# Graph attention and routed experts: the constants' block joined to the routing block, loads and weight preparation reordered

## What was changed

One block less, other places for loads and weight preparation.

The constants are now made inside the routing block, on the same engines, without a block boundary between. Their waits are split: the attention constants wait for four loads, the first logits for the router's two. VectorE makes mask, attention vectors and columns in iteration -2. TensorE transposes the columns and does all bias products in iteration -2 instead of -1, 0 and 1. The queue of SyncE now carries the adjacency and attention rows, one token group, W1, one token group, half of W2, one group, the other half, and the rest; the queue of ScalarE carries token group 0, the graph weight, the vectors, and the router. The weights' high parts move from iterations 0 to 2 to -2 to 1, and the low parts from 1 to 3 to -1 to 2; W1 and W2 have passes of their own.

```diff
-            BIASES = {0: range(0, E // 2), 1: range(E // 2, E)}
-            WEIGHTS = {0: range(0, 3), 1: range(3, 6), 2: range(6, E)}
+            HIGHS1 = {-2: range(0, E // 2), -1: range(E // 2, E)}
+            HIGHS2 = {0: range(0, E // 2), 1: range(E // 2, E)}
+            LOWS1 = {-1: range(0, E // 2), 0: range(E // 2, E)}
+            LOWS2 = {1: range(0, E // 2), 2: range(E // 2, E)}
...
+            def dve_fixed(dve):
+                dve.wait_ge(small_in, 64)
+                nc.vector.tensor_scalar(mask[:], adjs[:], 0.0, MASKED, ALU.is_equal, ALU.mult)
...
+                nc.vector.tensor_copy(identb[:], ident[:]).then_inc(fixed_ok, 1)
...
             def pe_front(pe, j, h):
                 pe.wait_ge(xnT_ok, 2 * j + h + 1)
+                if j == 0 and h == 0:
+                    pe.wait_ge(fixed_ok, 3)
...
-                if i == -1:
+                if i == -2:
                     pe_columns(pe)
-                for e in BIASES.get(i, ()):
-                    pe_bias(pe, e)
+                    for e in range(E):
+                        pe_bias(pe, e)
...  (ScalarE's iteration)
                 if has(i):
                     act_exp(act, i, 1)
+                for e in HIGHS1.get(i, ()):
+                    act_highs1(act, e)
+                for e in HIGHS2.get(i, ()):
+                    act_highs2(act, e)
                 if has(i + 1):
                     act_relu(act, i + 1, 0)
...
-                for e in WEIGHTS.get(i, ()):
-                    act_weights(act, e)
...  (VectorE's iteration)
-                if i == -1:
+                if i == -2:
+                    dve_fixed(dve)
                     dve_columns(dve)
...
-                for e in WEIGHTS.get(i - 1, ()):
-                    streams.append(dve_lows(dve, e))
+                streams.append(dve_lows1(dve, LOWS1.get(i, ())))
+                streams.append(dve_lows2(dve, LOWS2.get(i, ())))
...  (SyncE's queue)
-                    for o in range(1, 4):
-                        load_x(sp, o)
-                    sp.dma_start(vecs[0:B2, :], ...)   # and three more
+                    sp.dma_start(adjs[:], adj).then_inc(small_in, 16)
+                    for k in range(2):
+                        sp.dma_start(arow[:, k, :], ...).then_inc(small_in, 16)
+                    load_x(sp, 1)
                     for n in range(E // 2):
                         e = slice(2 * n, 2 * n + 2)
                         sp.dma_start(raw1[:, e, :], ...).then_inc(raw1_in[n], 16)
-                    load_x(sp, 4)
-                    for e in range(E):
-                        sp.dma_start(raw2[:, e, :], ...).then_inc(raw2_in[e // 2], 16)
-                    for o in range(5, TOKR):
+                    for k in range(2):
+                        load_x(sp, 2 + k)
+                        for e in range(k * E // 2, (k + 1) * E // 2):
+                            sp.dma_start(raw2[:, e, :], ...).then_inc(raw2_in[e // 2], 16)
+                    for o in range(4, TOKR):
                         load_x(sp, o)
...  (ScalarE's queue)
+                    load_x(act, 0)
+                    act.dma_start(gw[:], gnn_w).then_inc(small_in, 16)
+                    act.dma_start(vecs[0:B2, :], ...)   # and three more
+                    act.dma_start(wrs[:], wr).then_inc(router_in, 16)
+                    act.dma_start(brs[:], br.partition_broadcast(P)).then_inc(router_in, 16)
```

More of the change, by code:

```diff
@@ L164, in sb, with ps @@
                 return ctx.enter_context(nc.sbuf_tensor(name, shape, dt))
+            def ps(name, shape):
+                return ctx.enter_context(nc.psum_tensor(name, shape, F32))
             def sem(name):
@@ L170, in moe_kernel @@
             arow = sb("arow", [P, 2, D])
-            prod = sb("prod", [P, 2, D])
+            prod = sb("prod", [P, D])
             acol = sb("acol", [P, 2])
             small_in = sem("small_in")
+            router_in = sem("router_in")
             fills = sem("fills")
             iotas = sem("iotas")
+            zeros_ok = sem("zeros_ok")
             acols = sem("acols")
[L178 to L236, removed]
@@ L239, in moe_kernel @@
[L239 to L247, removed]
+            fixed_ok = sem("fixed_ok")
             xn = sb("xn", [P, OCT, D])
@@ L404, in pe_logits @@
                     pe.wait_ge(xhT_ok, 2 * j + h + 1)
+                    if h == 0 and j == 0:
+                        pe.wait_ge(router_in, 32)
                     if h == 0 and j >= 1:
@@ L723, in dve_choose @@
                 dve.wait_ge(lg_read, j + 1)
+                if j == 0:
+                    dve.wait_ge(router_in, 32)
                 chain.mark(nc.vector.tensor_tensor(lg[:], lg[:], each(brs[:]), ALU.add))
@@ L887, in pe_bias, with act_highs1 @@
                 mm.then_inc(b1_ps, 1)
-            def act_weights(act, e):
+            def act_highs1(act, e):
                 act.wait_ge(cols_ok, 1)
@@ L893, in act_weights, with act_highs2 @@
                                      scale=cols[:, LG + e:LG + e + 1]).then_inc(high1, 1)
+            def act_highs2(act, e):
                 act.wait_ge(raw2_in[e // 2], 32)
                 nc.scalar.copy(w2s[:, e, 0, :], raw2[:, e, :]).then_inc(high2, 1)
+            def dve_fixed(dve):
+                dve.wait_ge(small_in, 64)
+                nc.vector.tensor_scalar(mask[:], adjs[:], 0.0, MASKED, ALU.is_equal, ALU.mult)
+                for k in range(2):
+                    nc.vector.tensor_tensor_reduce(out=prod[:], in0=gw[:], in1=arow[:, k, :], scale=1.0,
+                                                   scalar=0.0, op0=ALU.mult, op1=ALU.add,
+                                                   accum_out=acol[:, k:k + 1]).then_inc(acols, 1)
+                    dve.wait_ge(acols, k + 1)
+                for k, to in enumerate((a1rep, a2rep)):
+                    nc.vector.tensor_scalar(to[:], acol[:, k:k + 1].to_broadcast([P, P]), SLOPE, None,
+                                            ALU.mult).then_inc(fixed_ok, 1)
+                nc.vector.tensor_copy(identb[:], ident[:]).then_inc(fixed_ok, 1)
             def dve_columns(dve):
@@ L908, in dve_bias, with dve_lows1, dve_lows2 @@
                 dve.wait_ge(bias_ok, 2)
[L910 to L919, removed]
-            BIASES = {0: range(0, E // 2), 1: range(E // 2, E)}
-            WEIGHTS = {0: range(0, 3), 1: range(3, 6), 2: range(6, E)}
+            def dve_lows1(dve, experts):
+                for e in experts:
+                    dve.wait_ge(high1, e + 1)
+                    dve.wait_ge(b1_ps, e + 1)
+                    nc.vector.scalar_tensor_tensor(w1s[:, e, 1, :], raw1[:, e, :], cols[:, LG + e:LG + e + 1],
+                                                   w1s[:, e, 0, :].bitcast(F32), ALU.mult, ALU.subtract
+                                                   ).then_inc(low1, 1)
+                    yield True
+            def dve_lows2(dve, experts):
+                for e in experts:
+                    dve.wait_ge(high2, e + 1)
+                    nc.vector.tensor_tensor(w2s[:, e, 1, :], raw2[:, e, :], w2s[:, e, 0, :].bitcast(F32),
+                                            ALU.subtract).then_inc(low2, 1)
+                    yield True
+            HIGHS1 = {-2: range(0, E // 2), -1: range(E // 2, E)}
+            HIGHS2 = {0: range(0, E // 2), 1: range(E // 2, E)}
+            LOWS1 = {-1: range(0, E // 2), 0: range(E // 2, E)}
+            LOWS2 = {1: range(0, E // 2), 2: range(E // 2, E)}
             def has(j):
@@ L1013, in _ @@
                 def _(sp):
-                    for o in range(1, 4):
-                        load_x(sp, o)
-                    sp.dma_start(vecs[0:B2, :], b1.rearrange("e (c p) -> (e c) p", p=P)).then_inc(vecs_in, 16)
-                    sp.dma_start(vecs[B2:LG, :], b2).then_inc(vecs_in, 16)
-                    sp.dma_start(vecs[LG:LB, :], ln_g).then_inc(vecs_in, 16)
-                    sp.dma_start(vecs[LB:NV, :], ln_b).then_inc(vecs_in, 16)
+                    sp.dma_start(adjs[:], adj).then_inc(small_in, 16)
+                    for k in range(2):
+                        a_k = gnn_a[k * D:(k + 1) * D, :].rearrange("d o -> (d o)")
+                        sp.dma_start(arow[:, k, :], a_k.partition_broadcast(P)).then_inc(small_in, 16)
+                    load_x(sp, 1)
                     for n in range(E // 2):
@@ L1022, in _ @@
                         sp.dma_start(raw1[:, e, :], w1[e].rearrange("e d h -> d e h")).then_inc(raw1_in[n], 16)
-                    load_x(sp, 4)
-                    for e in range(E):
-                        sp.dma_start(raw2[:, e, :].rearrange("p (c d) -> p c d", d=D),
-                                     w2[e].rearrange("(c p) d -> p c d", p=P)).then_inc(raw2_in[e // 2], 16)
-                    for o in range(5, TOKR):
+                    for k in range(2):
+                        load_x(sp, 2 + k)
+                        for e in range(k * E // 2, (k + 1) * E // 2):
```

(34 more changed lines are left out.)

## The program it belongs to

```python
# x: (128 graphs, 128 nodes, 128), adj: (128, 128), 8 experts, hidden 512, top 2
def gnn(h, adj, W, a):
    Wh = h @ W
    e = leaky_relu((Wh @ a[:128])[:, :, None] + (Wh @ a[128:])[:, None, :], 0.2)
    e = where(adj == 0, -inf, e)
    return softmax(e) @ Wh

def ffn(x, Wr, br, ln_g, ln_b, W1, b1, W2, b2):       # per token
    top_p, top_idx = top_k(softmax(x @ Wr + br), 2)
    xn = layernorm(x)
    y[e] = gelu((xn * ln_g[e] + ln_b[e]) @ W1[e] + b1[e]) @ W2[e] + b2[e]
    return sum over the two chosen e of weight * y[e]

x = x + gnn(layernorm(x), adj, W, a)
x = x + ffn(layernorm(x), ...)
```

## The kernel as it stood

| | |
|---|---|
| time before, median of 3 | 846.68 us (846.26 to 847.96) |
| profiled execution: its time, its span | 846.75 us, 844.8 us |
| mean granted clock of TensorE | 0.931 of full speed |
| TensorE, VectorE, ScalarE, GpSimd busy | 86%, 79%, 70%, 52% |
| HBM read, written | 53.19 MB, 55.57 MB |
| first expert-tile load issued | at 315.39 us |

### Its profile

How to read it: one execution, slowest core, us unless ns; L and a number is a source line. 1 busy time by engine, 2 the same in 40 slices (tenths; PEclk the granted TensorE clock), 3 DMA queues, 4 the chain that set the end, 5 groups by cost and what they waited for, 6 DMA issues and landing times.

```text
span 844.8 us, 19401 instructions
## 1 busy us (share of the span) xinstructions
PE 730.2 (86%) x4145; PEld 609.2 (72%) x4145; DVE 666.1 (79%) x2519; ACT 594.1 (70%) x1268; POOL 437.9 (52%) x462
## 2 busy tenths in 40 slices
PE   1699889898988408899999999999999999999990
PEld 1588778787877406678888888777888888888870
DVE  3587899999989755778888888787878887887870
ACT  2577798989887106677777777777777777777750
POOL 0000455655556740556666666656566666666663
PEclk9787799999999557999999999999999999999995
DMA  7700233431212295768665775797675645454420
GB/s 224 189 26 27 77 127 102 151 104 71 83 65 85 96 316 150 239 198 259 196 200 184 254 261 185 243 305 239 220 234 166 208 149 198 135 192 138 120 66 18
DMA packets 98784, 137.29 MB, mean 163 GB/s; under 512 B 11349, under 2 KB 79503, under 8 KB 98720
## 3 DMA queue, kind: packets, MB, share of 16 engines
q1 hardware_dynamic: 78944, 93.60, 36.1%
q0 software_dynamic: 18304, 42.39, 14.3%
q10 hardware_dynamic: 1472, 0.60, 0.3%
HBM read 53.19 MB, written 55.57 MB: 129 GB/s over the span
## 4 chain that ended last, share of the span: by engine, by line
PE 48%; DMA 4%; issue 3%; SPq 3%; DVE 2%; POOL 2%; ACT 0%; POOLq 0%; DVEq 0%; ACTq 0%
PE ps_l L1136 21%; PE ps_l L1148 20%; PE ps_x L1125 4%; PE ps_y L1157 3%; DMA xs<-first_rows 2%; POOL out L1223 1%; DMA second_rows<-xs 1%; DVE hs L1205 1%; DMA xs<-second_rows 1%; SPq L1252 0%; DVE hs L1197 0%; DVE xs L1215 0%; SPq L1253 0%; SPq L1236 0%; SPq L114 0%
## 5 line engine op out<-in xcount | busy, mean ns | idle before, releaser
L1136 PE MATMUL ps_l<-xT,w1c 128*128 128x512 f32 x912 | 245.0, 404 | 1.8 <-DVE xT L1190 1.5
L1148 PE MATMUL ps_l<-hs,w2c 128*128 128x512 f32 x912 | 229.4, 400 | 0.0
L1229 POOL DMA_INDIRECT second_rows<-xs x152 | 153.8, 1012 | 130.9 <-DVE xs L1215 93.6
L1205 DVE TENSOR_TENSOR hs<-hf,hs 128x512 fp32r<-128x512 f32 x304 | 211.3, 700 | 10.9 <-ACT hs L1177 2.1
L120 POOL DMA_INDIRECT first_rows<-stage x128 | 125.2, 978 | 170.5 <-DVE stage L794 130.2
L1170 ACT ACTIVATE hf<-ps_l,bias 128x512 f32<-128x512 f32 x304 | 195.3, 689 | 22.5 <-issue 8.3
L1223 POOL DMA_INDIRECT out<-xs x152 | 154.6, 1017 | 87.9 <-DVE xs L1215 50.5
L1136 PEld LDWEIGHTS ps_l<-xT,w1c 128*128 128x128 f32 x912 | 167.1, 190 | 36.4 <-issue 2.6
L1148 PEld LDWEIGHTS ps_l<-hs,w2c 128*128 128x128 f32 x912 | 165.8, 188 | 32.8
L1197 DVE CAST hs<-hf 128x512 fp32r<-128x512 f32 x152 | 76.8, 505 | 80.9 <-ACT hf L1170 79.8
L1183 ACT ACTIVATE yT<-ps_l,bias 128x512 f32<-128x512 f32 x76 | 52.4, 690 | 101.5 <-PE ps_l L1148 101.5
(11 more groups left out here) (151 smaller groups left out, 1017.8 us busy)
## 6 DMA issues: line engine op xcount, KB each, us to landing
xs<-first_rows SPq DMA_DIRECT2D x38, 520.0 KB, 4.2
xs<-second_rows SPq DMA_DIRECT2D x38, 516.0 KB, 3.8
w1c<-w1s SPq DMA_DIRECT2D x31, 512.0 KB
w2c<-w2s SPq DMA_DIRECT2D x31, 512.0 KB
tok<-in_x SPq DMA_DIRECT2D x15, 512.0 KB, 4.0
first_rows<-zeros SPq DMA_DIRECT2D x8, 520.0 KB, 5.8
second_rows<-zeros SPq DMA_DIRECT2D x8, 516.0 KB
second_rows<-xs POOLq DMA_INDIRECT x152
```

Source lines behind the costliest of these rows:

```text
L1136: last = nc.tensor.matmul(ps_l1[c][:], w1c[r][:, a, c * P:(c + 1) * P], xT[r][:, b, :], start=(n == 0), stop=(n == 2))
L1148: last = nc.tensor.matmul(ps_l2[:], w2c[r][:, a, c * D:(c + 1) * D], hs[r][:, b, c, :], start=(c == 0 and n == 0), stop=(c == HC - 1 and n ...
L1205: nc.vector.tensor_tensor(hs[q % 2][:, 1, c, :], hf[c][:], hs[q % 2][:, 0, c, :].bitcast(F32), ALU.subtract).then_inc(low_ok, 1)
L1229: nc.gpsimd.indirect_dma_start(out=seconds_dram, out_offset=bass.IndirectOffsetOnAxis(ap=xs[q][:, c, 0:1].bitcast(I32), axis=0), in_=xs[q] ...
```

## Timing with the edit

Run time went down by 1.1%.

The changed kernel took 839.57 us (834.54 to 840.72, median of 5 runs) against 847.96 us (846.26 to 850.41, 5 runs) of the kernel before on the same chip: ratio 0.9885, 95% interval 0.9852 to 0.9918. On the 846.68 us that the prediction started from, this ratio makes 836.9 us. The profiled run is the fastest of the five: 834.54 us, span 832.2 us. Now and then an execution falls into a slower state at a lower clock; the ratios leave such executions out.

What follows compares the result with a forecast made beforehand. No engine was taken to bound the first 32 us, where VectorE waits; later VectorE does. Gains of 10.8 us at the first scores and 1.5 us of moved low parts made 12.3 us: 834.4 us, range 829.5 to 839.5.

Steps and rivals of the forecast that it cites:

- the forecast of a gain: Whole kernel: faster by over 0.2% at 0.92; within 0.2% at 0.05, slower at 0.03.
- its sum: Whole kernel: 10.8 us from earlier first scores plus 1.5 us from low parts moved ahead, 12.3 us, giving 834.4 us.
- The head start: Routing start: first scores near 21 instead of 31.8 us, 10.8 us gained.
- The step that failed: TensorE before the first group: bias products wait for W1 until about 13 us, then take 2 us more.
- a lead made early: First scores to kernel end: VectorE is the later limit, busy 57.99 of 60 us, so 10.8 us should last.
- The moved work: VectorE's later iterations: four lows of 0.75 us moved ahead, 3.0 us, half counted: 1.5 us gained.
- The expert stage: Stage behind the routing: keeps its length, so no term in the 12.3 us.

## Looking back

### Why the forecast of a gain held, and its sum did not

**The main cause of the gain was not the one forecast.** It is the new places of the weights' high parts on ScalarE. Before, six, six and four of them stood at the end of ScalarE's iterations 0, 1 and 2, ahead of the next normalisation (six take 3.4 us); the change does four in each of its iterations -2 to 1, in 0 and 1 between exponentials and relu. With all weight parts put back, the other parts of the change kept, the kernel took 851.48 us, ratio 1.0022 to the kernel before; with only VectorE's low parts put back, 844.34 us, ratio 0.9931; with the whole change, 839.57 us, ratio 0.9885. In the traces iterations 1 to 4 of the routing, counted on VectorE, took 74.17, 66.04 and 60.76 us in these three, and 76.44 us in the kernel before: 8.1 us go to the high parts and 5.3 us to the low parts. Whether the high parts gain by what they stand in front of or by being done earlier was not separated. The traces speak for the earlier iterations: iteration 1 took 18.93 us with eight high parts at the new place and 18.42 us with six at the old one, while iterations 2 to 4, which had ten before and none after, became 8.6 us shorter together.

**The head start.** The prediction put the first scores near 21 us, 10.8 us of gain. The joined start alone does nearly that: 22.26 us with bias products and weight parts at their old places. The whole change reached 28.73 us, and at the next group the lead was -0.3 us. The step that failed: the bias products were sized as holding TensorE until W1 had landed at 13 us and 2 us more, to about 15 us. They held it from 9.55 to 23.33 us, 64 passes of 215 ns without a gap, so it was their own pace that counted and not the loads. At the start of the kernel they ran at half pace: in the variant that splits them, 32 passes take 6.96 us there and 3.63 us after the first group's front. With the weight parts at their old places, all products early cost 8.1 us at the first expert load (309.56 against 317.65 us), more than the 5.8 us that the joined start had won; the change with the products split into two halves took 829.71 us, ratio 0.9783.

**How a lead carries.** The prediction let a lead made early reach the end in full. Of the 9.5 us that the joined start alone wins at the first scores (22.26 against 31.76 us), 3.6 us go within group 0. The lead was back at 8.7 us after iteration 4, and 5.8 us were left at the first expert load (309.56 against 315.39 us), because iterations 13 to 15 took 3.2 us more than before; why is open.

**The moved work.** The prediction counted four low parts, at half their length: 1.5 us. Eight of the sixteen left iterations 1 to 4, the ones of W1: VectorE's work there fell from 62.68 to 56.57 us, 6.1 us, and putting the low parts back alone cost 5.3 us. VectorE's waiting there fell from 13.8 to 4.2 us. This 9.6 us was in no term of the sum; 7.3 us of it are the high parts' (11.5 us of waiting with all parts put back, 4.2 us with the low parts alone).

**The clock.** Before, TensorE had a granted clock of 0.75 to 0.82 in iterations 1 to 3; after, 0.88 to 1.00. It goes with the high parts on ScalarE: with the weight parts put back, TensorE idled 3.83 us for the normalisation and had 1.2 GHz for the next 6.8 us. In the kernel before, one-column bias products filled that time (46.02 to 49.65 us), and the clock fell all the same, from 1.00 before 49.5 us to 0.50 from 49.7 to 56.3 us; moving them one iteration earlier, half of them into TensorE's gap at 27 us, changed nothing (850.15 us, ratio 1.0007). The Trainium skill, "TensorE: Matmul & The Clock Gate", section "Loop structure matters more than you think", says that the loop nest decides whether matmuls run at full clock; these traces agree in that the same products in another order had 0.88 to 1.00 in place of 0.75 to 0.82. The clock probably has a part in the lost time: useless full-width products in those gaps made the variant with the weight parts put back 0.66% faster (ratio 0.9956 against 1.0022). How the 9.6 us divide between the plain wait for ScalarE and the clock was not settled.

**The expert stage.** The prediction let it keep its length. In the profiled run it was 3.8 us longer, with 10.2 us at 1.2 GHz between 333.7 and 388.3 us that the kernel before did not have; that the one made the other is not shown. The profiled run, 834.54 us with a mean granted clock of 0.947, is also the fastest of five; the others had 838.25 to 840.72 us at 0.937 to 0.944. So the profiled executions show 12.2 us of gain, the medians 8.4 us, and the ratio of 0.9885 some 9.7 us. Where the others lost their 4 to 6 us was not traced.

**The range.** That the sum of 12.3 us came near the measured gain was luck: errors offset each other. The head start was put at 10.8 us and was -0.3 us at group 1; iterations 1 to 4 were put at 1.5 us and gave 15.7 us; the expert stage was put at nothing and took 3.8 us back.

### What to carry to other kernels

When background work is spread over a pipeline, ask first what stands behind each piece on the same in-order engine, and in which iteration that engine is already full. Six copies ahead of TensorE's next input cost it a wait (3.83 us here), four copies ahead of VectorE's next input cost VectorE one (2.36 us here); the iterations that had no copies left were the ones that became shorter. Price small products by their passes and by the pace of the engine at that moment, and don't put all of them ahead of the first real work. A lead at the first instruction is not a lead at the end: follow it from stage to stage (9.5, 5.9, 8.7 and 5.8 us here).

### What the runs showed of the hardware

The clock view reads 1.00 for the first 26 us of these traces, but the durations there say half: eight transposing passes took 1.95 us at 23.19 us in the changed kernel and 1.09 us at 29.46 us in the variant with split bias products. The changed kernel's trace has no record of the clock before 26.5 us, and the view counts what has none as full. The Trainium skill, "TensorE: Matmul & The Clock Gate", section "What's actually happening", calls the throttled state the default; the durations here bear it out.

In the changed kernel 13.8 us of unbroken one-column products (9.55 to 23.33 us) left TensorE at that half pace; the full-width products behind them were at full pace from 26.77 us on (eight passes of 128 columns in 1.06 us). And half clock is not always paid for: with only the low parts put back, an iteration with the clock at 0.69 and VectorE busy 16.44 us lasted 16.66 us, and an iteration at full clock took 18.93 us, ScalarE busy for 18.32 of them, where the same iteration with all parts put back took 18.42 us at 0.81 with two weight copies fewer.
